# Moving the three-way split of the row maxima from VectorE to GpSimd, with maxima 27 units ahead

## The chip, the cores and the metric

The kernel runs on one core of a Trainium2 chip. The metric is the time of one execution on the device, in microseconds (us). A core has TensorE (PE in the profile; PEld is its weight load), VectorE (DVE), ScalarE (ACT), GpSimd (POOL) and SyncE (SP); here SP only issues transfers. Each engine runs its own list of instructions strictly in order and waits on semaphores that others raise.

## The reference, cut to what matters

Four sequences of 512 rows and 256 columns go through a cross attention with 16 heads of 16 columns, and then through a mixture of 32 experts (four chosen for each row) beside a shared feed-forward layer.

```python
x = x + attention(k=ctx, q=layernorm(x), v=ctx)      # softmax(q k^T / 4) v, 16 heads
x = x + experts(layernorm(x))                        # router, top 4 of 32, shared layer
```

The change lies in the attention. The softmax subtracts from each row of scores its maximum. This kernel computes every score matrix twice: once with queries on the partitions, to find the maxima, and once with keys on the partitions, for the exponentials. The maxima enter the second product as three extra rows of the query operand, each a bf16 number, whose sum is the negated float32 maximum.

## The kernel before

**Units, groups, slots.** The attention is cut into 256 units (head and quarter of 128 rows). Sixteen units make a group (four heads, `UNITS` = 16), sixteen groups make the whole, four groups a batch. All engines walk the same `slots()`, from -31 to 260. I call the position in a batch of 64 slots its place. In slot s:

- PE makes the score product of unit s (L666, `s_bank`, called S here), then the product for the maxima of unit s + `AHEAD` (L678, `m_bank`, called M), every fourth slot the four products with the values (L692), and then whatever `stage_plan` has put in that slot: projections of keys (K) and queries (Q), transposes and so on, all through one bank, `misc`.
- ACT takes the exponential of S (L880) and then the stages of the slot before.
- DVE reduces M to a column of `mx` (L1267), then splits maxima, then its stages, among them YT at place 7 of every group (L1175 and L1177, the division by the softmax's sums), the statistics of the norms, and the routing steps after slots 115 and 179.

There are three banks each for S and M, so M can be three units ahead of the reductions.

**The maxima's way.** When the sixteen reductions of group g are done, `split_maxima` makes the three parts on DVE: a cast to bf16 (L1130), the rest (L1132), in the next slot its cast (L1134), the last rest (L1136), and the 32x32 transposes into `mturn` (L1139). That is in slots 16g - 9 and 16g - 8. SP then moves the three rows in four transfers into the query operand (`shift_rows`, L512), placed in SP's list by `ROW_SLOT` at slot 16g - 7. PE waits for them ahead of S of slot 16g (`shift`).

**What else stands in SP's list.** `store_parts` (L482) of a projection, which waits until its three-way split is finished; on ACT a projection's two copies, and for batches 1 to 3 on GpSimd the three operations of `split_projection` (L410 to L412). After K's second half (slot 59 of a batch) also `load_ctx` (L450). Then the copies of the split operands, `stack_block` (L504). Within one slot, the stages' transfers are issued ahead of `shift_rows`.

**GpSimd's list.** `split_projection`, `values`, `norm_scaling` (L1029, L1030, four of L1042, and a bias L1023) and from slot 133 on the indirect transfers of tokens (`scatter_tokens`, L1054), one every three slots in the order of the list. GpSimd does not wait for slots: it runs its list as fast as the semaphores allow.

Of the kernel before, what the change touches and what calls it, by code (L numbers as in the profile page):

```python
# [56 lines left out]
BG = H // GH  # L57
UNITS = QT * GH
ALL = GROUPS * UNITS
AHEAD = 25  # L60
LAG = 3
S_BANKS, M_BANKS = 3, 3
P_RING = 8
# [15 lines left out]
def stage_plan():  # L79

    at = {}

    def put(slot, name, *arg):
        at.setdefault(slot, []).append((name, *arg))


    for u, stage in enumerate((("K", 0, 0), ("NT", 0, 0), ("NT", 0, 1), ("Q", 0, 0), ("K", 0, 1), ("Q", 0, 1))):  # L90
        put(-AHEAD - 6 + u, *stage)
    for u, stage in ((-25, ("NT", 1, 0)), (-23, ("NT", 1, 1)), (-20, ("K", 1, 0)), (-16, ("K", 1, 1)),
                     (-11, ("Q", 1, 0)), (-4, ("Q", 1, 1))):
        put(u, *stage)
    for b in range(2, B):
        s = UNITS * BG * (b - 1)
        for u, name, c in ((-32, "NT", 0), (-29, "NT", 1), (-16, "K", 0), (-5, "K", 1), (-2, "Q", 0), (3, "Q", 1)):
            put(s + u, name, b, c)
    for g in range(GROUPS):
        if g + 1 < GROUPS:  # L100
            put(UNITS * (g + 1) + 6, "YT", g)
    for b in range(B - 1):
        s = UNITS * BG * (b + 1)
        for u, name, c in ((11, "AT", 0), (14, "AT", 1), (19, "WC", 0), (27, "WC", 1),
                           (43, "XT", 0), (46, "XT", 1), (51, "LG", 0), (64, "RK", 0)):
            put(s + u, name, b, c)
    return at
# [43 lines left out]

NORM_SLOTS = {(1, 0): FIRST_SLOT, (1, 1): FIRST_SLOT + 3}
for _b in range(2, B):
    NORM_SLOTS[(1, _b)] = UNITS * BG * (_b - 1) - 45
for _b in range(B - 1):
    NORM_SLOTS[(2, _b)] = UNITS * BG * (_b + 1) + 29
NORM_NO = {k: n for n, k in enumerate(sorted(NORM_SLOTS, key=NORM_SLOTS.get))}
# [5 lines left out]
    return (which, b) in ((1, 0), (2, B - 1))  # L163


ROW_SLOT = {UNITS * g - AHEAD + UNITS + 2: g for g in range(GROUPS)}
QUARTERS = P // 32


# [17 lines left out]
def build(nc, x, ctxn, ctxT, wkT, wqT, wcT, bk, bq, bc, rwT, rb, sgT, suT, sdT, wall, out):  # L187
# [4 lines left out]
    with ExitStack() as ctx:  # L192
# [6 lines left out]
        def sem(name):  # L199
            return ctx.enter_context(nc.semaphore(name))  # L200
# [133 lines left out]
        v_rdy = sem("v_rdy")  # L334
        m_full = sem("m_full")
        m_done = sem("m_done")
        msp = sem("msp")
        shift = [sem(f"shift{i}") for i in range(2)]
        s_full = sem("s_full")
# [627 lines left out]
        def _(pool):  # L967
# [11 lines left out]
                                    pattern=[[-1, P]], channel_multiplier=1))  # L979
            pool.tensor_copy(identb[:, :], ident[:, :]).then_inc(idents, 2)  # L980
            link(pool.memset(minus_half[:, :], -0.5))
            link(pool.memset(zeros[:, :], 0.0))
            pool.nop().then_inc(zero_rdy, 1)
            for i in range(2):
# [41 lines left out]
            def norm_scaling(which, b):  # L1026
# [20 lines left out]
                if which == 1:  # L1047
                    add_bias(b)

            def scatter_tokens(n):  # L1050

                t, j = divmod(n, TOPK)
                pool.wait_ge(slots_rdy, t // QT + 1)
                pool.indirect_dma_start(slot_rows, bass.IndirectOffsetOnAxis(ap=slot_i[:, n:n + 1], axis=0),  # L1054
                                        xrow[:, t, :], None).then_inc(scattered, 16)

            for s in slots():
                if s == 2:
                    constants()
                if s in SCATTER_SLOTS:  # L1060
                    scatter_tokens(SCATTER_SLOTS.index(s))
                for (which, b), slot in NORM_SLOTS.items():
                    if s == slot + (QT // 2 + 1) * norm_gap(which, b):
                        norm_scaling(which, b)
                for name, *arg in STAGES_AT.get(s, ()):
                    if name in ("K", "Q") and arg[0]:
                        split_projection(pool, link, arg[0], name, arg[1])
                    if (name, *arg) == ("K", 0, 1):
                        values(0)
                    if (name, *arg) == ("K", 1, 1):  # L1070
                        values(1)
                b, u = divmod(s, UNITS * BG)
                if u == LAG + 4 and b >= 1 and b + 1 < B:
                    values(b + 1)
# [34 lines left out]
        def _(dve):  # L1109
# [7 lines left out]
                dve.wait_ge(dchain, chain[0])  # L1117

            dve.memset(ones[:, :], 1.0).then_inc(ones_rdy, 1)
            link(dve.memset(msplit[:, :, :], 0.0))  # L1120

            def split_maxima(g, step):

                m = mx[:, g % 2, :].rearrange("p (t j) -> p t j", t=QT)
                r = mres[:, :].rearrange("p (t j) -> p t j", t=QT)
                if step == 0:
                    dve.wait_ge(m_done, UNITS * (g + 1))
                    if g:
                        dve.wait_ge(msp, g)
                    link(dve.tensor_copy(msparts[0], m))  # L1130
                elif step == 1:
                    link(dve.tensor_tensor(r, m, msparts[0], ALU.subtract))  # L1132
                elif step == 2:
                    link(dve.tensor_copy(msparts[1], r))  # L1134
                else:
                    link(dve.tensor_tensor(msparts[2], r, msparts[1], ALU.subtract))  # L1136
                    if g:
                        dve.wait_ge(shift[(g - 1) % 2], 16 * QUARTERS * ((g - 1) // 2 + 1))
                    dve.transpose(mturn[:, :].rearrange("p (q t) -> p t q", t=QT), msplit[:, :, :]).then_inc(msp, 1)  # L1139

            def norm_scaling(which, b):
                done = norm1 if which == 1 else norm2
# [117 lines left out]
            for s in slots():  # L1260
                n = s + AHEAD
                if 0 <= n < ALL:
                    g, b, h, t, j = unit(n)
                    if n % UNITS == 0 and g >= 2:
                        dve.wait_ge(msp, g - 1)
                    dve.wait_ge(m_full, n + 1)
                    dve.tensor_reduce(mx[:, g % 2, t * GH + j:t * GH + j + 1], m_bank[n % M_BANKS][:, :], AX.X, ALU.max,  # L1267
                                      negate=True).then_inc(m_done, 1)
                g, u = divmod(n - UNITS, UNITS)
                if 0 <= g < GROUPS and u < 2:  # L1270
                    split_maxima(g, 2 * u)
                    split_maxima(g, 2 * u + 1)
                for st in STAGES_AT.get(s - 1, ()):
                    stage(*st)
                    if st[0] in ("K", "Q") and st[1] == 0:
                        split_projection(dve, link, 0, st[0], st[2])
                for (which, b), slot in NORM_SLOTS.items():
                    for t in range(QT):
                        if s == slot + t // 2 * norm_gap(which, b):
                            norm_statistics(which, b, t)  # L1280
                for b, slot in ROUTE_SLOT.items():
                    if s == slot + 1:
                        route_sub(b)
                    for step in range(ROUTE_STEPS):
                        if s == slot + 4 + step:
                            route(b, step)
                    for step in range(PLACE_STEPS):
                        if s == slot + 15 + step:
                            place(b, step)
# [157 lines left out]
```

## Time and profile before

| | us |
|---|---|
| median of 3 runs (lowest, highest) | 590.96 (590.49, 591.6) |
| the profiled execution | 590.17 |
| its span, first to last instruction | 588.4 |
| PE busy | 524.9 (89%) |
| DVE busy | 383.2 (65%) |
| ACT busy | 311.5 (53%) |
| GpSimd busy | 291.0 (49%) |
| mean granted TensorE clock | 0.947 of full speed |

The attention with its slots takes from 34 us to 321 us of the span; the shared layer, the experts and the sum of their outputs follow. A row of the timeline begins with its start and its duration in us; [.. <- ..] at its end is the idle time of the engine just before it and what ended it. SPq rows are transfers as SP issues them.

### The profile page before, as it was taken

The page shows a single profiled execution, that of the slowest core. Times are in us where ns is not written, and L with a number is a line of the kernel's source. Part 1 is how long each engine was busy: PE and PEld are TensorE (multiplying, and loading weights), DVE is VectorE, ACT ScalarE, POOL GpSimd, SP SyncE. Part 2 cuts the span into 40 slices and gives each one's busy share as a digit, 9 for nine tenths or more (in the row PEclk, how much of TensorE's full clock was granted, in tenths as well). Part 3 has the DMA queues.
Part 4 walks back from the last instruction along what each step waited for, and adds up shares of the span by engine and source line. Part 5 has one row for each costly group of instructions (what it writes and reads, how often), then busy time and mean ns, then how long its engine had stood idle before and what let it go on. Part 6 is the DMA issues. An engine that isn't in the chain of part 4 may idle for free. (4 is left out here: it accounts for less than half of the span.)

```text
span 588.4 us, 11245 instructions
## 1 busy us (share of the span) xinstructions
PE 524.9 (89%) x2811; PEld 302.7 (51%) x2812; DVE 383.2 (65%) x1222; ACT 311.5 (53%) x641; POOL 291.0 (49%) x379
## 2 busy tenths in 40 slices
PE   2777899999999888989998898989999999999965
PEld 0232223334343233423423555549999999999643
DVE  2477797768968778788775237336666666666374
ACT  1222566675665655646577212127777777778100
POOL 4545350160813473503352047725777777777283
PEclk9587899998999898988999999999999999999978
DMA  9575262037300178101101994864555556554693
GB/s 218 175 232 170 83 154 55 29 116 171 82 2 29 55 230 214 59 1 40 55 18 41 399 436 174 283 212 139 175 167 178 175 161 181 169 175 145 220 412 128
DMA packets 60104, 90.57 MB, mean 154 GB/s; under 512 B 8262, under 2 KB 50854, under 8 KB 59558
## 3 DMA queue, kind: packets, MB, share of 16 engines
q1 hardware_dynamic: 50214, 66.69, 37.1%
q0 software_dynamic: 7680, 21.37, 10.1%
q10 hardware_dynamic: 2176, 2.10, 1.0%
q8 instruction: 16, 0.26, 0.2%
q14 instruction: 18, 0.15, 0.1%
HBM read 55.56 MB, written 34.28 MB: 153 GB/s over the span
## 5 line engine op out<-in xcount | busy, mean ns | idle before, releaser
L1267 DVE TENSOR_REDUCE mx<-m_bank 128x1 f32<-128x512 f32 x256 | 164.2, 681 | 52.7 <-PE m_bank L678 51.6
L880 ACT ACTIVATE weights<-s_bank 128x512 f32<-128x512 f32 x256 | 141.7, 603 | 89.9 <-PE s_bank L666 89.2
L678 PE MATMUL m_bank<-weights 96*128 96x512 bf16 x256 | 103.5, 410 | 17.8 <-DVE mx L1267 14.1
L1093 POOL DMA_INDIRECT choice_rows<-late,dest_k x96 | 94.3, 982 | 33.4 <-POOL dest_k L1085 22.4
L666 PE MATMUL s_bank<-weights 99*128 99x512 bf16 x256 | 99.8, 398 | 8.0 <-DMA weights<-mturn 6.9
L785 PE MATMUL m_bank<-late,early 128*128 128x128 f32 x768 | 102.9, 278 | 0.0
L785 PEld LDWEIGHTS m_bank<-late,early 128*128 128x128 f32 x768 | 94.7, 194 | 0.3 <-issue 0.2
L1054 POOL DMA_INDIRECT slot_rows<-xrow,slot_i x64 | 62.5, 977 | 47.6 <-DVEq L1258 28.1
L692 PE MATMUL o_bank<-weights 128*32 128x512 f32 x512 | 71.3, 631 | 0.0
L678 PEld LDWEIGHTS m_bank<-weights 96*128 96x128 bf16 x256 | 29.6, 116 | 65.7 <-DVE mx L1267 44.1
L666 PEld LDWEIGHTS s_bank<-weights 99*128 99x128 bf16 x256 | 26.1, 103 | 69.6 <-ACT weights L880 31.8
L1383 DVE TENSOR_TENSOR late<-m_bank,late 128x128 f32<-128x128 f32 x96 | 28.0, 292 | 49.1 <-ACT late L922 49.0
L911 ACT COPY early<-weights 128x512 f32 x96 | 58.3, 609 | 1.4 <-DVE early L1354 1.4
L898 ACT ACTIVATE early<-s_bank 128x512 f32<-128x512 f32 x16 | 9.6, 597 | 79.4 <-PE m_bank L728 79.4
L410 POOL TENSOR_TENSOR early<-early 128x512 f32<-128x512 f32 x12 | 13.9, 1158 | 73.9 <-ACT early L849 73.9
L1029 POOL TENSOR_SCALAR rstd<-mv 128x4 f32<-128x4 f32 x8 | 1.9, 234 | 92.5 <-DVE mv L1164 92.5
L607 PE MATMUL misc<-early,late 128*128 128x512 f32 x64 | 38.2, 727 | 10.1 <-DMA early<-in_ctxT 6.4
L1354 DVE TENSOR_TENSOR early<-m_bank,early 128x512 f32<-128x512 f32 x16 | 11.0, 689 | 45.7 <-ACT early L898 39.6
L1372 DVE COPY late<-s_bank 128x256 f32<-128x256 f32 x96 | 40.2, 418 | 0.3 <-PE s_bank L775 0.3
L775 PE MATMUL s_bank<-ident,late 128*128 128x128 f32 x192 | 37.0, 275 | 2.1 <-DMA late<-slot_rows 2.0
L775 PEld LDWEIGHTS s_bank<-ident,late 128*128 128x128 f32 x192 | 27.1, 142 | 12.5 <-DVE early L1354 2.8
L932 ACT ACTIVATE late<-s_bank,chosen 128x256 f32<-128x256 f32 x48 | 22.8, 474 | 16.7 <-DVE chosen L1386 11.2
(158 smaller groups left out, 765.5 us busy)
## 6 DMA issues: line engine op xcount, KB each, us to landing
late<-slot_rows SPq DMA_DIRECT2D x96, 134.0 KB
weights<-in_wall SPq DMA_DIRECT2D x4, 3072.0 KB, 21.4
weights<-parts SPq DMA_DIRECT2D x36, 256.0 KB, 4.9
weights<-choice_rows SPq DMA_DIRECT2D x16, 512.0 KB, 11.8
parts<-early SPq DMA_DIRECT2D x16, 384.0 KB, 2.6
slot_rows<-zeros SPq DMA_DIRECT2D x33, 134.0 KB
weights<-parts SPq DMA_DIRECT2D x24, 128.0 KB, 2.5
early<-in_ctxT SPq DMA_DIRECT2D x4, 512.0 KB, 4.7
```

Of the source, the lines that this page charges most:

```text
L607: mm = pe.matmul(misc[:, :], w[:, i, c * P:(c + 1) * P], act[:, i, :], start=i == 0, stop=i == C - 1)
L666: pe.matmul(s_bank[s % S_BANKS][:, :], ks[b % 2][0:ROWS, h, t * P:(t + 1) * P], qs[b % 2][0:ROWS, h, :], start=True, stop=True).then_inc(s ...
L678: pe.matmul(m_bank[n % M_BANKS][:, :], qs[b % 2][0:SHIFT_ROW, h, t:T:QT], ks[b % 2][0:SHIFT_ROW, h, :], start=True, stop=True).then_inc(m_ ...
L692: mm = pe.matmul(o_bank[0][32 * j:32 * (j + 1), :], vaug[b % 2][:, t, h + j, :], expo[(first + j) % P_RING], start=t == 0, stop=t == QT - 1)
L775: mm = pe.transpose(s_bank[r % 2][:, i * P:(i + 1) * P], xg[:, r, i * P:(i + 1) * P], ident[:, :])
L785: mm = pe.matmul(m_bank[q][:, a * P:(a + 1) * P], gate_up[q][:, 2 * i + a, :], xT[q][:, i, :], start=i == 0, stop=i == C - 1)
L880: act.activation(expo[s % P_RING], s_bank[s % S_BANKS][:, :], ACT.Exp, scale=SCALE).then_inc(exp_done, 1)
L911: act.copy(gate_up[r % 2], weights[:, bass.ds(w, 2 * C * EH)].rearrange("p (c n) -> p c n", c=2 * C))\
L1054: pool.indirect_dma_start(slot_rows, bass.IndirectOffsetOnAxis(ap=slot_i[:, n:n + 1], axis=0), xrow[:, t, :], None).then_inc(scattered, 16)
L1093: pool.indirect_dma_start(choice_rows, bass.IndirectOffsetOnAxis(ap=dest_k[r][:, 0:1], axis=0), yo[:, r, :], None).then_inc(z_out[r], 16)
L1267: dve.tensor_reduce(mx[:, g % 2, t * GH + j:t * GH + j + 1], m_bank[n % M_BANKS][:, :], AX.X, ALU.max, negate=True).then_inc(m_done, 1)
L1372: dve.tensor_copy(xT[r % 2], s_bank[r % 2][:, 0:D].rearrange("p (c t) -> p c t", c=C)).then_inc(x_rdy, 1)
```

## The change

The split's four operations go from DVE to GpSimd, at slot 16g - 11, as soon as the group's reductions are done. DVE keeps only the transposes, and does them five slots later in its own counting (slot 16g - 6), after a wait for GpSimd's parts. `AHEAD` grows from 25 to 27. SP's four transfers move to slot 16g - 5. The norms of batches 2 and 3 are placed seven slots earlier and the stages of batch 1's projections one or two. The clearing of `msplit` goes to GpSimd too.

```diff
-AHEAD = 25
+AHEAD = 27
...
-    for u, stage in ((-25, ("NT", 1, 0)), (-23, ("NT", 1, 1)), (-20, ("K", 1, 0)), (-16, ("K", 1, 1)),
+    for u, stage in ((-27, ("NT", 1, 0)), (-25, ("NT", 1, 1)), (-22, ("K", 1, 0)), (-17, ("K", 1, 1)),
...
-    NORM_SLOTS[(1, _b)] = UNITS * BG * (_b - 1) - 45
+    NORM_SLOTS[(1, _b)] = UNITS * BG * (_b - 1) - 52
...
-ROW_SLOT = {UNITS * g - AHEAD + UNITS + 2: g for g in range(GROUPS)}
+TURN_GAP = 5
+ROW_SLOT = {UNITS * g - AHEAD + UNITS + TURN_GAP + 1: g for g in range(GROUPS)}
...
+            def split_maxima(g):
+
+                m = mx[:, g % 2, :].rearrange("p (t j) -> p t j", t=QT)
+                r = mres[:, :].rearrange("p (t j) -> p t j", t=QT)
+                pool.wait_ge(m_done, UNITS * (g + 1))
+                if g:
+                    pool.wait_ge(msp, g)
+                link(pool.tensor_copy(msparts[0], m))
+                link(pool.tensor_tensor(r, m, msparts[0], ALU.subtract))
+                link(pool.tensor_copy(msparts[1], r))
+                pool.tensor_tensor(msparts[2], r, msparts[1], ALU.subtract).then_inc(msp_parts, 1)
...
+                g, u = divmod(s + AHEAD - UNITS, UNITS)
+                if u == 0 and 0 <= g < GROUPS:
+                    split_maxima(g)
...
+            def turn_maxima(g):
+
+                dve.wait_ge(msp_parts, g + 1)
+                if g:
+                    dve.wait_ge(shift[(g - 1) % 2], 16 * QUARTERS * ((g - 1) // 2 + 1))
+                dve.transpose(mturn[:, :].rearrange("p (q t) -> p t q", t=QT), msplit[:, :, :]).then_inc(msp, 1)
...
-                if 0 <= g < GROUPS and u < 2:
-                    split_maxima(g, 2 * u)
-                    split_maxima(g, 2 * u + 1)
+                if 0 <= g < GROUPS and u == TURN_GAP:
+                    turn_maxima(g)
```

Three places in the engines' lists show what this moves. The first is DVE between the reductions of slot 39 and the turn of group 3, before (RECIPROCAL and the row after it are YT):

```order
L1267 TENSOR_REDUCE mx<-m_bank 128x1 x15
L1130 CAST msplit<-mx 128x4x4
L1132 TENSOR_TENSOR mres<-mx,msplit 128x16
L1175 RECIPROCAL den<-misc 128x16
L1177 TENSOR_TENSOR late<-misc,den 128x4x64
L1267 TENSOR_REDUCE mx<-m_bank 128x1
L1134 CAST msplit<-mres 128x4x4
L1136 TENSOR_TENSOR msplit<-mres,msplit 128x4x4
L1139 STREAM_TRANSPOSE mturn<-msplit 128x4x32
```

The same place in DVE's list after the change:

```order
L1272 TENSOR_REDUCE mx<-m_bank 128x1 x13
L1180 RECIPROCAL den<-misc 128x16
L1182 TENSOR_TENSOR late<-misc,den 128x4x64
L1272 TENSOR_REDUCE mx<-m_bank 128x1 x3
L1144 STREAM_TRANSPOSE mturn<-msplit 128x4x32
```

Four small operations are gone, and between YT and the transposes stand three reductions where there was one.

The second place is SP's list from the rows of group 3 on, through the stages K (slots 48 and 59) and Q of batch 2, before (`parts<-early` is `store_parts`, `weights<-mturn` is `shift_rows`):

```order
L512 DMA weights<-mturn 3x4x128 x4
L482 DMA parts<-early 128x3x512
L512 DMA weights<-mturn 3x4x128 x4
L482 DMA parts<-early 128x3x512
L450 DMA early<-in_ctxT 128x2x512
L482 DMA parts<-early 128x3x512 x2
L504 DMA weights<-parts 16x16x512
```

And after:

```order
L514 DMA weights<-mturn 3x4x128 x4
L484 DMA parts<-early 128x3x512 x2
L452 DMA early<-in_ctxT 128x2x512
L514 DMA weights<-mturn 3x4x128 x4
L484 DMA parts<-early 128x3x512 x2
L506 DMA weights<-parts 16x16x512 x2
```

The rows of group 4 stood ahead of the store of K's second half and of the load of the next context; now they stand behind both. The same store has moved ahead of the rows of group 8.

The third place is GpSimd's list near the attention's end, from the last norm within it, before:

```order
L1029 TENSOR_SCALAR rstd<-mv 128x4
L1030 TENSOR_TENSOR rstd<-rstd,minus_half 128x4
L1042 TENSOR_SCALAR xrow<-xres,mv,rstd 128x256 x4
L1054 DMA slot_rows<-xrow,slot_i 69760x268 x6
L1029 TENSOR_SCALAR rstd<-mv 128x4
```

And after:

```order
L1033 TENSOR_TENSOR rstd<-rstd,minus_half 128x4
L1045 TENSOR_SCALAR xrow<-xres,mv,rstd 128x256 x4
L1069 DMA slot_rows<-xrow,slot_i 69760x268
L1060 CAST msplit<-mx 128x4x4
L1061 TENSOR_TENSOR mres<-mx,msplit 128x16
L1062 CAST msplit<-mres 128x4x4
L1063 TENSOR_TENSOR msplit<-mres,msplit 128x4x4
L1069 DMA slot_rows<-xrow,slot_i 69760x268 x5
```

The split of the last group stands behind the whole norm and one indirect transfer.

## Rows read from the trace of the kernel before

**Rows 1.** Groups by line, DVE, attention: busy us, mean ns, idle before

```profile
L1267 DVE TENSOR_REDUCE mx<-m_bank 128x1 f32<-128x512 f32 x256 | 164.2, 681 | 52.7 <-PE m_bank L678 51.6 <-DVE slot_i L1257 0.3
...
L1130 DVE CAST msplit<-mx 128x16 bf16<-128x16 f32 x16 | 5.1, 319 | 0.0
...
L1134 DVE CAST msplit<-mres 128x16 bf16<-128x16 f32 x16 | 3.5, 219 | 0.0
```

**Rows 2.** Timeline of DVE, group 3: start us, duration us, instruction

```profile
95.56 0.69 DVE L1267 TENSOR_REDUCE mx<-m_bank 128x1 f32<-128x512 f32 x1 [1.07 <-PE m_bank L678]
96.17 0.16 DVE L1130 CAST msplit<-mx 128x16 bf16<-128x16 f32 x1
...
96.58 0.26 DVE L1175 RECIPROCAL den<-misc 128x16 f32<-128x16 f32 x1
...
97.21 0.68 DVE L1267 TENSOR_REDUCE mx<-m_bank 128x1 f32<-128x512 f32 x1
...
98.22 0.47 DVE L1139 STREAM_TRANSPOSE mturn<-msplit 128x128 bf16<-128x128 bf16 x1
```

**Rows 3.** Timeline of PE, the first S of group 3

```profile
102.86 0.39 PE L666 MATMUL s_bank<-weights 99*128 99x512 bf16 x1 [0.55 <-DMA weights<-mturn]
```

**Rows 4.** Timeline of DVE, the split of group 5

```profile
129.22 1.15 DVE L1130 CAST msplit<-mx 128x16 bf16<-128x16 f32 x1
130.41 0.94 DVE L1132 TENSOR_TENSOR mres<-mx,msplit 128x16 f32<-128x16 f32 x1
```

**Rows 5.** Timeline of POOL at the same time

```profile
129.18 1.16 POOL L412 TENSOR_TENSOR early<-early 128x512 bf16<-128x512 f32 x1
130.28 1.04 POOL L993 COPY weights<-early 128x1024 f32<-128x1024 f32 x1
```

**Rows 6.** Windows: length, busy of PE, PEld, DVE, ACT, POOL, granted clock, DMA

```profile
129.50:132.90 3.40, 1.78 (x12) 0.40 (x11) 3.26 (x7) 1.49 (x3) 1.82 (x2) 1.00 0.48 149
132.90:136.30 3.40, 3.40 (x11) 1.57 (x10) 3.22 (x7) 1.59 (x4) 0.00 (x0) 0.50 0.15 48
```

**Rows 7.** Timeline of SP, around the rows of group 4

```profile
114.60 2.95 SPq L512 DMA_DIRECT2D weights<-mturn  x4
121.14 0.37 SPq L482 DMA_DIRECT2D parts<-early  x1
121.56 0.48 SPq L450 DMA_DIRECT2D early<-in_ctxT  x1
```

**Rows 8.** Timeline of POOL, last operation of K's split, batch 2

```profile
119.96 1.16 POOL L412 TENSOR_TENSOR early<-early 128x512 bf16<-128x512 f32 x1
```

**Rows 9.** Timeline of PE, the first S of group 4

```profile
120.45 0.38 PE L666 MATMUL s_bank<-weights 99*128 99x512 bf16 x1
```

**Rows 10.** Timeline of PE, the first S of group 0

```profile
60.58 0.38 PE L666 MATMUL s_bank<-weights 99*128 99x512 bf16 x1 [2.73 <-DMA weights<-mturn]
```

**Rows 11.** Timeline of SP, the store of K's second half, batch 3

```profile
190.75 5.67 SPq L482 DMA_DIRECT2D parts<-early  x2
```

**Rows 12.** Timeline of PE, the second S of group 8

```profile
194.37 0.59 PE L666 MATMUL s_bank<-weights 99*128 99x512 bf16 x1
```

**Rows 13.** Timeline of POOL, the last norm within the attention

```profile
298.62 0.23 POOL L1029 TENSOR_SCALAR rstd<-mv 128x4 f32<-128x4 f32 x1 [13.39 <-DVE mv L1164]
298.94 1.04 POOL L1030 TENSOR_TENSOR rstd<-rstd,minus_half 128x4 f32<-128x4 f32 x1
300.08 4.85 POOL L1042 TENSOR_SCALAR xrow<-xres,mv,rstd 128x256 f32<-128x256 f32 x4
305.76 1.10 POOL L1054 DMA_INDIRECT slot_rows<-xrow,slot_i  x1 [0.83 <-POOL xrow L1042]
```

**Rows 14.** Timeline of SP, the rows of group 15 and the weights' load

```profile
305.87 2.92 SPq L512 DMA_DIRECT2D weights<-mturn  x4
323.29 0.81 SPq L550 DMA_DIRECT2D weights<-in_wall  x2
```

**Rows 15.** Timeline of PE, the first S of group 15

```profile
309.90 0.82 PE L666 MATMUL s_bank<-weights 99*128 99x512 bf16 x3 [0.41 <-DMA weights<-mturn]
```

More of the change, by code:

```diff
@@ L336, in build @@
         m_done = sem("m_done")
+        msp_parts = sem("msp_parts")
         msp = sem("msp")
@@ L981, in _ @@
             link(pool.memset(minus_half[:, :], -0.5))
+            link(pool.memset(msplit[:, :, :], 0.0))
             link(pool.memset(zeros[:, :], 0.0))
@@ L1119, in _ @@
             dve.memset(ones[:, :], 1.0).then_inc(ones_rdy, 1)
[L1120 to L1139, printed above, removed]
+            def turn_maxima(g):
[3 more added lines that the diff above has]
+                dve.transpose(mturn[:, :].rearrange("p (q t) -> p t q", t=QT), msplit[:, :, :]).then_inc(msp, 1)
             def norm_scaling(which, b):
```

## The prediction

> **What bounds the kernel now.** I looked first at which engine waits for which in the attention, since nothing else is touched. DVE's 256 reductions are its largest item (164.2 us), yet DVE stood idle 51.6 us ahead of them, waiting for PE [rows 1]. So over the whole stage DVE is not the bound, and time taken off it counts only where it is late. Then I read the timeline group by group, from S to S. One chain decides in most groups: the reductions, the turn on DVE, SP's four transfers, and the first S of the next group. In group 3 the reduction of slot 39 starts at 95.56, the split takes its first part at 96.17, YT follows at 96.58, a reduction at 97.21, the turn at 98.22 [rows 2], and the S that needs the rows starts at 102.86, having waited for nothing but them [rows 3]. From the end of the turn (98.69) to S are 4.2 us, of SP's issues and the transfers' latency. What the change is worth is read from that chain: when does the turn end, when can SP issue, and when can GpSimd deliver.
>
> **Part 1: the split leaves DVE, and the turn comes two slots later.** In a plain group the new order on DVE is reduction, YT, three reductions, turn. A reduction takes 0.61 of DVE's time (95.56 to 96.17), YT 0.63 (96.58 to 97.21) [rows 2]. So the turn starts at 95.56 + 0.61 + 0.63 + 3 x 0.61 = 98.63 instead of 98.22: 0.4 later. The four operations removed and the two reductions added nearly cancel, and S follows 4.2 us behind the turn as before. PE reaches that S earlier, since the split no longer holds up the reductions and with them PE's M products, but it only waits longer. Six groups (1, 3, 7, 11, 13, 14) are of this kind: 6 x 0.4 = **+2.4 us**. Bounds: 0, if the lag of DVE ahead of the turn shrinks as much, and +3.5 with ten groups.
>
> **Part 2: waits of DVE's split for GpSimd go.** In group 5 the cast takes 1.15 and the subtraction 0.94 [rows 4], where they take 0.16 and 0.2 in group 3 [rows 2]. Each starts just behind a GpSimd operation (129.18 for 1.16, 130.28 for 1.04) and ends with it [rows 5]. Over the sixteen groups the first cast's mean is 319 ns and the second's 219 [rows 1]: 16 x 0.155 + 16 x 0.055 = 3.4 us over what they cost undisturbed, and 0.8 for the subtraction, 4.2 in all, nearly all of it in groups 5 and 9. After the change GpSimd's own list delivers the parts there about 1.3 us behind its last projection operation, in time for the turn. Less 2 x 0.4 for the turn's place, and with no half clock right behind (rows 6 show full clock, then 0.50 for the 3.4 us in which PE catches up): **-3.3 us**. Bounds: -5, and -2 if only the second half of each wait was on the path.
>
> The Trainium skill, SBUF — State Buffer, section "Who interferes with whom", says that GpSimd and a VectorE cast or an operation with two SBUF inputs lock one another out of a shared port pair for a whole instruction. By that rule the -3.3 is real, and the transposes, one SBUF input, stay free of it; if the long casts had another reason, the term would be 0 and the sum 3.3 higher.
>
> **Part 3: routing.** Behind slots 115 and 179 DVE has a routing step in nearly every slot and is the late engine. Four operations of about 0.2 (96.17 to 96.58 are two of them [rows 2]) less: 0.8 us each. In group 12 this counts: **-0.8 us**. In group 8 it is swallowed by part 4.
>
> **Part 4: SP's list.** SP waits in order. The four transfers of group 4 now stand behind the store of K's second half and the load of the next context. Before, they were issued at 114.60, and the store at 121.14, the load at 121.56 [rows 7], because the store waits for GpSimd's split, which ends at 119.96 + 1.16 = 121.12 [rows 8]. So the rows of group 4 can be issued at 121.56 + 0.48 = 122.1 at the earliest, and S starts 4.1 later (4.0 from the first issue to S in group 15 [rows 14, 15], 4.2 from the turn in group 3), at 126.2, where it started at 120.45 [rows 9]: **+5.8 us**, during which PE has nothing else, since S is next in its list. Behind them are queued on SP the stores of Q and the operand blocks; nobody needs those soon. After an idle time that long I expect the clock to fall from 2.4 to 1.2 GHz: it did behind a stretch in which PE was busy for 1.78 of 3.4 us, and stayed at 0.50 for the next 3.4 [rows 6]. That costs half of these, as PE is late there: **+1.7 us**. Group 8 has the same exchange. Its store comes at 190.75 [rows 11], so the rows go at 191.2 and S starts at 195.3. But PE stood idle there anyway, waiting for the routing mask until the second S started at 194.37 [rows 12]; that S now follows at about 195.6, or 0.5 earlier because DVE and so the projection are less late: **+1.0 us** (0.7 to 1.3). Bounds for part 4: +5 if the projection reaches GpSimd a us earlier, and +11 if the store and the load, which are large and just ahead on the same queues, delay the small rows, and a second stretch at half clock follows.
>
> **Part 5: GpSimd's list.** For group 15 the split stands behind the norm and one indirect transfer. They run to 305.76 + 1.10 = 306.86 [rows 13], while the old split was over and SP issued at 305.87 [rows 14]. The four small operations on GpSimd are not in the trace. Nearest from below is DVE's 0.2 each (0.8 together); from above the power function on 128x4, 1.14 from start to start (298.94 to 300.08), 4.6 together; the scaling of the same 128x4, 0.32 from start to start (298.62 to 298.94), gives 1.3 [rows 13], and I take it, as it is a simple operation of nearly this size. Then the parts are there at 308.2, the turn ends at 308.7, S starts 4.1 later at 312.8 instead of 309.90 [rows 15]: **+2.9 us** (2.4 to 6.2). PE's idle time of 3.5 us lets the clock fall, at a place where ACT paces: half of 1.7, **+0.9 us**. The split at place 21 of a batch stands behind the norm moved there; it comes out about even with the turn, 0 to +0.4.
>
> The Trainium skill, GPSIMD Engine Reference, section "4.1 Engine selection", puts elementwise work on VectorE, since GpSimd is about twice as slow with two inputs. By that rule, as an estimate, the four would take 2 x 0.17 x 4 = 1.4 instead of 1.3, and the sum would be 0.1 higher; the rule speaks against the change only where GpSimd is late, as in group 15.
>
> **Part 6: the prologue and the end.** The two units more ahead of S of group 0 fit into the 2.73 us for which PE waited there for SP [rows 10], which waited for a projection's store that still stands ahead: 0. After the attention every step hangs on its end (SP loads the expert weights at 323.29 [rows 14]), so a delay passes on whole.
>
> **Part 7: the clock at the other waits.** In a plain group like group 3 PE waits 0.55 ahead of S [rows 3]; with the 0.4 of part 1 and the 0.8 by which the split held PE up, that becomes about 1.7. Some such wait may bring half clock for 3.4 us, 1.7 each; one that is there now may go. I take **+1.3** net; bounds -2 and +7.
>
> **Sum.** 2.4 - 3.3 - 0.8 + 5.8 + 1.7 + 1.0 + 2.9 + 0.9 + 1.3 = 11.9. The profiled execution took 590.17 with its span of 588.4; 590.17 + 11.9 = 602.1, **602 us**. The median of the three runs is 590.96, 0.8 above that execution, within what I leave open.
>
> **Rivals.**
>
> *Faster: the relief of DVE carries and the lists don't hold.* If GpSimd finishes K's split before the turn of group 4, and the norm before the last split, parts 4 and 5 vanish, and with a clock that doesn't fall in the routing stretches another 1.7 goes: 2.4 - 3.3 - 1.6 - 1.7 = -4.2, **586 us**. For it: DVE is busy 3.26 of 3.4 us in a stretch where PE idles [rows 6]. Against it: it needs K's split over by 120.45 - 4.1 - 0.9 = 115.4, and it ended at 121.12 [rows 8], paced by PE and ACT, which the change doesn't hurry. Chance 0.06.
>
> *About the same.* The store's wait shrinks to one or two us, and parts 2, 3 and 7 pay: 590.2 + 11.9 - 7.5 - 4 = **590.6 us**. It needs the same as above by half. Chance 0.06.
>
> *Slower, but less: the loss on SP is absorbed.* While PE waits for group 4, DVE and ACT empty their lists and the projections of Q run ahead, so that group 5 makes up some: half of part 4 comes back, and no drop of the clock is added. 602 - 4.2 - 1.3 = **596.5 us**. Chance 0.18.
>
> *Slower by the clock.* Each plain group's longer wait brings half clock: five of them, 5 x 1.7 = 8.5 instead of 1.3: **609 us**. For it: in the stretch ahead of the half clock of rows 6 PE had waited for about as long. Against it: there it had waited in several places, not in one. Chance 0.12.
>
> *The change doesn't do what it says: DVE now waits for GpSimd.* If the four operations take 4.6 instead of 1.3, the turn is late in groups 2, 5, 9, 11 and 15, by 3 or less each: 602 + 10 = **612 us**. Chance 0.04.
>
> My forecast has the rest, 0.54.
>
> **Range and chances.** The range reaches from 595 to 609, to the case with part of the loss absorbed and to the one with the clock: 0.54 + 0.18 + 0.12 less their tails, some 0.8. Runs of this kernel tell a difference of 0.2% (1.2 us) from none. Slower by more: 0.54 + 0.18 + 0.12 + 0.04 = 0.88. Within: 0.06. Faster: 0.06.
>
> **What would show it.** In the timeline of SP, the rows of group 4 issued right behind a store and a load, near 122, and PE idle 5 to 6 us with the wait put down to `mturn`; the same near 191 at group 8. At the end, GpSimd's four operations behind an indirect transfer and S of group 15 some 3 us after the one before it. In plain groups the distance from S to S grows by 0.4, with PE's wait ahead of it over 1.5. DVE's small operations of 1 us gone. I am wrong if the rows of group 4 leave SP before K's store, if plain groups get shorter, or if GpSimd's four operations take more than 2 us.

## The result, and the profile after

| | before | after |
|---|---|---|
| median of the runs, us | 591.18 | 611.8 |
| lowest, highest | 590.49, 591.6 | 604.79, 613.89 |
| the profiled execution | 590.17 | 610.68 |
| its span | 588.4 | 608.9 |
| mean granted clock of TensorE | 0.947 | 0.934 |
| PE, DVE, GpSimd busy | 524.9, 383.2, 291.0 | 526.3, 371.7, 303.9 |

The changed kernel takes 1.0326 times as long, 95% interval [1.0278, 1.0375]: about 19 us more by that ratio, 20.6 by the medians and 20.5 between the two profiled executions. I had forecast 11.9, and the range ended at 609. The ratio leaves out the execution of 613.89 us, which counts as slow, while the medians are over all executions.

All of it is in the attention. S of group 0 starts at 60.32 (before 60.58 [rows 10]), the last S at 341.0 (before 320.6), and what follows is as long as it was. The groups of DVE, by line over the attention (busy us, mean ns, idle before), answer to [rows 1]; this view begins at 60 us and has 229 of the 256 reductions and 15 of the 16 turns:

```profile
L1272 DVE TENSOR_REDUCE mx<-m_bank 128x1 f32<-128x512 f32 x229 | 148.3, 681 | 76.8 <-PE m_bank L680 75.5 <-DVE slot_i L1262 0.8
...
L1144 DVE STREAM_TRANSPOSE mturn<-msplit 128x128 bf16<-128x128 bf16 x15 | 6.8, 456 | 3.5 <-POOL msplit L1063 3.5
```

DVE is less busy and idles more: over all 256 reductions 82.3 us, where it was 52.7. It waited for GpSimd's parts once, 3.5 us. The loss is at PE; this is one line of the page's costliest groups:

```profile
L668 PE MATMUL s_bank<-weights 99*128 99x512 bf16 x256 | 103.0, 411 | 35.0 <-DMA weights<-mturn 34.3
```

34.3 us of waiting for the rows of the maxima. Where it lies is seen in three timelines. A plain group, DVE and then PE [rows 2, 3]:

```profile
97.15 0.69 DVE L1272 TENSOR_REDUCE mx<-m_bank 128x1 f32<-128x512 f32 x1 [1.00 <-PE m_bank L680]
97.76 0.25 DVE L1180 RECIPROCAL den<-misc 128x16 f32<-128x16 f32 x1
98.04 0.42 DVE L1182 TENSOR_TENSOR late<-misc,den 128x256 f32<-128x256 f32 x1
98.38 1.88 DVE L1272 TENSOR_REDUCE mx<-m_bank 128x1 f32<-128x512 f32 x3
100.17 0.46 DVE L1144 STREAM_TRANSPOSE mturn<-msplit 128x128 bf16<-128x128 bf16 x1
...
104.80 0.39 PE L668 MATMUL s_bank<-weights 99*128 99x512 bf16 x1 [1.74 <-DMA weights<-mturn]
```

The turn starts 3.02 us behind the start of the reduction ahead of YT, where part 1 said 3.07, and PE waits 1.74, where part 7 said about 1.7. But that reduction itself starts 1.6 us later than before (97.15 for 95.56), and 3.4 us at half clock, from 88.6 to 92.0, lie ahead of it. Group 4: SP, then PE [rows 7, 9]:

```profile
124.58 0.37 SPq L484 DMA_DIRECT2D parts<-early  x1
124.98 0.49 SPq L452 DMA_DIRECT2D early<-in_ctxT  x1
125.52 2.96 SPq L514 DMA_DIRECT2D weights<-mturn  x4
...
129.97 0.61 PE L668 MATMUL s_bank<-weights 99*128 99x512 bf16 x1 [5.92 <-DMA weights<-mturn]
```

The turn ended at 118.35. Its rows leave SP at 125.52, behind the store and the load, and S starts 4.45 later. Group 15: GpSimd, SP, PE [rows 13 to 15]:

```profile
313.50 4.83 POOL L1045 TENSOR_SCALAR xrow<-xres,mv,rstd 128x256 f32<-128x256 f32 x4
319.16 1.10 POOL L1069 DMA_INDIRECT slot_rows<-xrow,slot_i  x1 [0.83 <-POOL xrow L1045]
320.28 0.20 POOL L1060 CAST msplit<-mx 128x16 bf16<-128x16 f32 x1
320.57 0.22 POOL L1061 TENSOR_TENSOR mres<-mx,msplit 128x16 f32<-128x16 f32 x1
320.86 0.20 POOL L1062 CAST msplit<-mres 128x16 bf16<-128x16 f32 x1
321.14 0.22 POOL L1063 TENSOR_TENSOR msplit<-mres,msplit 128x16 bf16<-128x16 f32 x1
...
321.89 2.92 SPq L514 DMA_DIRECT2D weights<-mturn  x4
...
325.94 0.82 PE L668 MATMUL s_bank<-weights 99*128 99x512 bf16 x3 [3.29 <-DMA weights<-mturn]
```

Both places look as foretold. What the forecast had too small stands in the windows behind them (length, busy of PE, PEld, DVE, ACT, POOL, granted clock, DMA) [rows 6]:

```profile
122.70:126.10 3.40, 1.36 (x5) 0.30 (x3) 0.69 (x1) 1.75 (x3) 2.16 (x3) 1.00 0.18 59
126.10:129.50 3.40, 0.00 (x0) 0.00 (x0) 0.00 (x0) 0.00 (x0) 2.52 (x3) 0.50 0.73 214
129.50:132.90 3.40, 2.93 (x10) 0.92 (x14) 1.53 (x3) 1.77 (x3) 0.00 (x0) 0.50 0.34 116
132.90:136.30 3.40, 3.40 (x12) 0.91 (x5) 1.24 (x2) 1.13 (x3) 0.00 (x0) 0.50 0.00 0
136.30:139.70 3.40, 3.40 (x18) 1.14 (x16) 1.50 (x3) 1.72 (x4) 0.00 (x0) 0.99 0.00 0
...
324.10:327.50 3.40, 1.56 (x11) 0.37 (x11) 0.00 (x0) 1.14 (x3) 2.79 (x3) 1.00 0.34 123
327.50:330.90 3.40, 3.40 (x19) 3.00 (x15) 0.00 (x0) 1.56 (x3) 0.08 (x1) 0.50 0.12 43
330.90:334.30 3.40, 3.40 (x15) 1.08 (x15) 0.87 (x3) 1.77 (x4) 0.00 (x0) 0.50 0.00 0
334.30:337.70 3.40, 3.40 (x16) 1.44 (x16) 1.65 (x9) 1.36 (x3) 0.00 (x0) 0.50 0.00 0
```

The clock goes to 1.2 GHz for 10.2 us at each of the two places, not for 3.4. At group 4 the first 3.9 of them still lie in the wait and 6.4 behind it; at group 15 all of them lie behind it, in products. From the first S to the last the stretches at half clock add up to 49 us; before they were 24.

From S to S, group by group, the delay against the kernel before is +1.9 at group 3, +9.5 at group 4, +10.2 at group 7, +13.5 at group 8, +13.7 at group 14, +16.0 at group 15 and +20.4 at the last S. So three places carry it: group 4, group 8, and group 15 with its tail. Between groups 8 and 14 gains and losses of 0.3 to 2.4 us a group cancel; the 10.2 us at half clock that the kernel before had there, from 259.2, are not in the changed kernel.

### The profile page after: what moved, and what is told of

It is laid out like the page before. It is cut to its first block and busy times, and to the rows that moved or that the text cites. A ratio compares the mean times of both kernels' runs of the same rounds, so it can differ in the third digit from the quotient of the medians.

```text
span 608.9 us, 11228 instructions
## 1 busy us (share of the span) xinstructions
PE 526.3 (86%) x2811; PEld 305.5 (50%) x2812; DVE 371.7 (61%) x1157; ACT 311.7 (51%) x641; POOL 303.9 (50%) x444
## 5 line engine op out<-in xcount | busy, mean ns | idle before, releaser
L1272 DVE TENSOR_REDUCE mx<-m_bank 128x1 f32<-128x512 f32 x256 | 165.0, 681 | 82.3 <-PE m_bank L680 80.9
L668 PE MATMUL s_bank<-weights 99*128 99x512 bf16 x256 | 103.0, 411 | 35.0 <-DMA weights<-mturn 34.3
L787 PE MATMUL m_bank<-late,early 128*128 128x128 f32 x768 | 101.6, 275 | 0.0
L787 PEld LDWEIGHTS m_bank<-late,early 128*128 128x128 f32 x768 | 93.4, 192 | 0.3 <-issue 0.2
L694 PE MATMUL o_bank<-weights 128*32 128x512 f32 x512 | 72.9, 643 | 0.0
```

The source lines that it names most:

```text
L668: pe.matmul(s_bank[s % S_BANKS][:, :], ks[b % 2][0:ROWS, h, t * P:(t + 1) * P], qs[b % 2][0:ROWS, h, :], start=True, stop=True).then_inc(s ...
L694: mm = pe.matmul(o_bank[0][32 * j:32 * (j + 1), :], vaug[b % 2][:, t, h + j, :], expo[(first + j) % P_RING], start=t == 0, stop=t == QT - 1)
L787: mm = pe.matmul(m_bank[q][:, a * P:(a + 1) * P], gate_up[q][:, 2 * i + a, :], xT[q][:, i, :], start=i == 0, stop=i == C - 1)
```

## The experiments

Times are medians. The kernel before was run again beside each set of experiments, so runs of different sets are compared by their ratios to it; 0.01 of ratio is 5.9 us. A difference between two of these ratios is known to some 3 us, or 4 where both have four runs. S(n) is the S of slot n.

| run | median us | ratio to before, 95% interval |
|---|---|---|
| after | 611.8 | 1.0326 [1.0278, 1.0375] |
| e1 rows first | 595.68 | 1.0050 [1.0014, 1.0086] |
| e2 before, rows late | 604.53 | 1.0192 [1.0138, 1.0245] |
| e3 last split on VectorE | 605.53 | 1.0208 [1.0152, 1.0264] |
| e4 products in every wait | 599.45 | 1.0114 [1.0061, 1.0168] |
| e5 = e1 + e3 | 588.17 | 0.9962 [0.9924, 0.9999] |
| e6 gap 3 + e3 | 583.48 | 0.9883 [0.9820, 0.9946] |
| e7 = e5 + products | 582.17 | 0.9840 [0.9788, 0.9892] |
| e8 split on VectorE ahead of the turn | 598.60 | 1.0136 [1.0084, 1.0187] |
| e9 split on VectorE, old places | 593.65 | 1.0026 [0.9986, 1.0065] |
| e10 the tables alone | 587.22 | 0.9940 [0.9901, 0.9979] |
| e11 = e6 + products | 579.48 | 0.9793 [0.9737, 0.9849] |
| e12 products at groups 4 and 15 | 605.97 | 1.0240 [1.0179, 1.0301] |

**e1: SP's order undone in the changed kernel.**

```diff
             for s in slots():
+                if s in ROW_SLOT:
+                    shift_rows(ROW_SLOT[s])
                 for name, *arg in STAGES_AT.get(s, ()):
...
-                if s in ROW_SLOT:
-                    shift_rows(ROW_SLOT[s])
```

> The changed kernel with one edit: in a slot that has both, SP's list holds the mturn row transfers ahead of K's or Q's stores, as it did before the change. Theory A (SP's order is the largest loss, as predicted in part 4): S of groups 4 and 8 no longer waits some 5 us for its rows, so S(64) comes 7 to 10 us earlier and the last S 9 to 11 us earlier; 601 to 603 us. Rival B (the late turn alone holds S up, whatever the order): waits of 4 us stay ahead of groups 4 and 8, 608 us or more.

Measured: 0.0276 of ratio less, 16 us, more than theory A had. SP now issues the rows of group 4 right behind the turn and the store six us later:

```profile
120.46 2.95 SPq L514 DMA_DIRECT2D weights<-mturn  x4
126.66 0.37 SPq L484 DMA_DIRECT2D parts<-early  x1
127.08 0.48 SPq L452 DMA_DIRECT2D early<-in_ctxT  x1
```

Rival B falls: the store takes its place behind the rows and nobody misses it. From S to S the changed kernel is slower than e1 by 9.2 us at group 4 (6.1 up to its S, 3.0 behind it), by 6.4 at group 8 and by 3.5 at groups 10 and 11, where its wait is 3.17 for 2.27 and 6.8 us at half clock follow; the rest is -2.2. The wait ahead of group 15 stayed (3.29 us), with 13.7 us of half clock behind it.

**e2: SP's order alone, in the kernel before.**

```diff
-ROW_SLOT = {UNITS * g - AHEAD + UNITS + 2: g for g in range(GROUPS)}
+ROW_SLOT = {UNITS * g - AHEAD + UNITS + 4: g for g in range(GROUPS)}
```

> The kernel before with one edit: the mturn row transfers stand two slots later in SP's list, which puts those of groups 4 and 8 behind K's stores; the split stays on VectorE at its old slots. Theory A: this edit alone brings back most of the loss, a wait of 4 to 6 us ahead of groups 4 and 8 and lower clock behind them, +8 to +11 us, 599 to 602 us. Rival B (split on GpSimd and the later turn carry the loss): within 3 us of the kernel before, 591 to 594 us.

Measured: ratio 1.0192, 11 us; its 604.5 are above theory A's 602. One number in one table gives more than half of the loss, with VectorE's split untouched:

```profile
123.20 0.49 SPq L450 DMA_DIRECT2D early<-in_ctxT  x1
123.73 2.96 SPq L512 DMA_DIRECT2D weights<-mturn  x4
...
128.32 0.61 PE L666 MATMUL s_bank<-weights 99*128 99x512 bf16 x1 [6.04 <-DMA weights<-mturn]
```

From S(64) to S(80) it needs 21.2 us, where the kernel before needs 18.0: 3.2 more behind the wait, with 10.2 us at half clock from within the wait on and 3.4 more further on, where the kernel before has 3.4 in all.

**e3: the last group's split back on VectorE.**

```diff
-                if u == 0 and 0 <= g < GROUPS:
+                if u == 0 and 0 <= g < GROUPS - 1:
                     split_maxima(g)
...
             def turn_maxima(g):
-                dve.wait_ge(msp_parts, g + 1)
+                if g < GROUPS - 1:
+                    dve.wait_ge(msp_parts, g + 1)
+                else:
+                    (waits for the group's reductions and the last turn, and the split's four operations, on dve)
```

> The changed kernel with the split of group 15 alone put back on VectorE, right ahead of its turn, so that it no longer stands behind the normalisation and the indirect transfer in GpSimd's list. Theory A: the wait of 3.3 us ahead of group 15 goes, and the low clock behind it with it: 5 to 7 us, 605 to 607 us. Rival B (only the wait goes, the low clock comes anyway): 3 us, 608.5 to 609.5 us. Rival C (another wait is late next there): under 1 us.

Measured: 0.0118 less, 7 us; by the medians 6.3, in the range of theory A. PE waits 0.54 ahead of group 15, and the last S comes 10.70 us behind S(240), as before (10.70), where the changed kernel needs 15.06.

```profile
325.92 0.82 PE L668 MATMUL s_bank<-weights 99*128 99x512 bf16 x3 [0.54 <-DMA weights<-mturn]
```

So the tail at half clock costs 4.4 us, more than the wait that brings it (2.9 over before).

**e4: the waits kept, PE busy in them.** Ahead of the wait, PE makes products whose result S overwrites.

```diff
+                    if s >= S_BANKS:
+                        pe.wait_ge(exp_done, s - S_BANKS + 1)
                     if s % UNITS == 0:
+                        for _ in range(FILL.get(g, 6)):
+                            pe.matmul(s_bank[s % S_BANKS][:, :], (S's operands without the three rows), start=True, stop=True)
                         pe.wait_ge(shift[g % 2], 16 * QUARTERS * (g // 2 + 1))
-                    if s >= S_BANKS:
-                        pe.wait_ge(exp_done, s - S_BANKS + 1)
```

> The changed kernel with every wait left as long as it is, but TensorE does not stand idle in it: ahead of the wait for each group's rows it computes products whose results S overwrites (28, 22, 14 and 16 of them ahead of groups 4, 8, 10 and 15, none ahead of group 0, 6 elsewhere). Theory C (the clock that the waits cost was sized too low: about 13 us of the 20 us lost, not 3.9): the granted clock stays at 1.00 through the stretch of the score products, and 8 to 13 us come back, 599 to 604 us. Rival D (the waits alone cost, the clock's share is the 4 us that were predicted, and some added products overrun their wait): 608 to 612 us.

Measured: 0.0212 less, 12.5 us, with nothing earlier on SP or GpSimd. The rows of group 4 again leave 7.2 us behind the turn; but the window that starts in that wait is at full clock throughout (timeline of PE, in which 25 of the 28 products were recorded, then the window):

```profile
123.79 5.56 PE L669 MATMUL s_bank<-weights 96*128 96x512 bf16 x25
129.19 0.38 PE L672 MATMUL s_bank<-weights 99*128 99x512 bf16 x1
```

```profile
126.10:136.30 10.20, 10.20 (x51) 3.88 (x49) 4.47 (x7) 4.79 (x10) 2.07 (x4) 1.00 0.29 90
```

From S(64) to S(80) it needs 15.87 us. Theory C holds in that the clock costs much more than my 3.9. Its 13 of 20 is too high a share for the change, though: the kernel before has half clock too, and e7 and e11 show what the same products bring where the long waits are gone.

**e5, e6, e7: both places mended.** e5 is e1 and e3 together; e6 has `TURN_GAP = 3` in place of 5 and the edit of e3; e7 is e5 with products (20 ahead of group 0, 10 ahead of group 10, 6 elsewhere).

> The changed kernel with both earlier edits: rows ahead of K's and Q's stores in SP's list, and group 15's split on VectorE. If these two are the places of the loss, the run without the first (595.7 us) loses its wait of 3.29 us ahead of group 15 and most of the 5.7 us by which its tail stretches: 587 to 590 us, at or below the kernel before. If something else in the changed kernel costs as well, 592 to 595 us.

> The changed kernel with TURN_GAP 3 in place of 5, and group 15's split on VectorE: the turn and the row transfers come two slots earlier, so that SP's list has the rows ahead of K's stores without a change of its rule, and the waits of 1.4 to 1.7 us ahead of groups 1 to 3 shrink. If the late turn costs beside the two places: 1 to 3 us under the run with both edits and a gap of 5, 584 to 588 us. If it is hidden: the same as that run.

> The changed kernel with both edits and with products in the waits that are left (20 ahead of group 0, 10 ahead of group 10, 6 elsewhere; S overwrites them), so that TensorE stands idle in none. Clock theory: the half-clock stretches of the score products that begin behind a wait for rows go (some 17 us in the run with the rows first up to group 3), and each microsecond of them is worth 0.2 to 0.4: 3 to 6 us under the run with both edits alone, 582 to 586 us. Rival (the fill costs as much as it brings): equal to it or up to 2 us above.

Measured: e5 0.9962, nominally below the kernel before. The two places are the loss: from after to e5 it is 21.5 us. e6 is below it by 0.0079 of ratio (4.7 us, while the intervals overlap): behind group 0, its waits for the rows are all under 1.2 us. I had expected 584 at the least. e7 is 0.0122 below e5, 7 us, a little more than expected, with no half clock in the attention behind slot 0. The rival of a fill that costs what it brings falls.

**e8 and e9: the whole split on VectorE in e5.** In e8 its four operations stand right ahead of the turn, in e9 in the old two slots, the second of them four slots ahead of it:

```diff
+                if 0 <= g < GROUPS and u < 2:
+                    split_on_vector(g, u)
                 if 0 <= g < GROUPS and u == TURN_GAP:
                     turn_maxima(g)
```

(e9; in e8 the four are the first in `turn_maxima`.)

> The changed kernel with the rows first and the whole split of every group on VectorE, right ahead of its turn: only the engine of the split differs from the run with both edits (for groups 0 to 14). Theory of part 2 of the prediction (GpSimd takes 1 us of work and VectorE's waits for the shared port off VectorE, 3.3 us in all, half of it felt): 1 to 4 us above that run, 590 to 593 us. Rival (VectorE's time there lies under other waits, or the ops cost the same on either engine): within 1 us of it.

> The changed kernel with the rows first and the split on VectorE again, but in its old two places (the last maximum's slot and the next) and the turn five slots behind, as in the changed kernel. Against the run with everything on VectorE right ahead of the turn (598.6 us) only the burst of four ops ahead of the turn is gone; against the run with both edits (588.2 us) only the engine differs. If the engine's time is the cause of the 10 us between those two: 596 to 599 us. If the burst ahead of the turn is: 588 to 591 us. The prediction's own terms for the engine (3.3 us) put it at 590 to 592 us.

Measured: e8 1.0136, e9 1.0026. My expectation for e8 was 6 us too low, since I had left out that four chained operations ahead of a late turn make it later. e9 takes that away: 6.5 us of the 10 were the burst, 3.8 are the engine, against the 3.3 + 0.8 of parts 2 and 3. So 593.65 lies between the ranges that I had named for one cause alone. The intervals of e5 and e9 just overlap, so the 3.8 is no better than a likely value; but its mechanism is plain in e9's trace. The operations with their shortest, median and longest duration in ns, then one long one in DVE's timeline beside GpSimd's:

```profile
L1147 DVE CAST msplit<-mx x16: 164/166/1106, 51.7 to 303.2; 128x16 bf16<-128x16 f32 x16
L1148 DVE TENSOR_TENSOR mres<-mx,msplit x16: 174/175/942, 52.3 to 303.4; 128x16 f32<-128x16 f32 x16
L1150 DVE CAST msplit<-mres x16: 164/165/2377, 53.9 to 303.9; 128x16 bf16<-128x16 f32 x16
```

```profile
83.58 2.38 DVE L1150 CAST msplit<-mres 128x16 bf16<-128x16 f32 x1
...
83.56 2.36 POOL L1025 TENSOR_TENSOR xres<-xres,bc_s 128x1024 f32<-128x1024 f32 x1 [0.19 <-POOL xrow L1044]
```

A cast of 0.165 takes 2.38 when it starts just behind GpSimd's addition of 2.36, and ends with it. The Trainium skill, SBUF — State Buffer, section "Who interferes with whom", says of VectorE's mode with two ports, which a cast can enter, that whoever issues first has the shared ports for its whole instruction and the other is blocked; these rows agree, and the transposes (450/451/456 ns in this trace) stay free of it, also the two that run beside a cast of 0.61 and a scaling of 1.22 us on GpSimd. Over their medians the split's operations on DVE add up to 7.8 us in e9, to 4.5 in the kernel before, where part 2 had 4.2, and to nothing in e5. So of 7.8 us about half was felt.

**e10: the tables alone.** Maxima 27 ahead and the slots that go with it, the split and turn of before. As they keep their distance to the reductions, the turn stands at slot 16g - 10, two slots earlier than before against the S that needs it.

> The tables of the changed kernel alone (maxima 27 units ahead, the stages' and normalisations' slots that go with it), with the split, the turn and the row transfers on VectorE and at the distances of the kernel before. If the loss were in these tables: 595 us or more. If they cost nothing or give a little (two slots more room for the turn): 587 to 591 us, the kernel before within 2 us; what the split's move then brings is this run less the run with a gap of 3.

Measured: 0.9940, a gain of 3.5 us, in which the two slots more room for the turn are included: behind group 0 PE waits for rows at group 10 alone. Nothing of the loss is here. Against e6, as that expectation set it out, the split's move brings 0.0057 of ratio, 3.4 us, near the 3.8 above; e6 has its turn two slots later, and the two intervals overlap.

**e11: a version that beats both.** e6 with products (18 ahead of group 0, 3 elsewhere).

> A version to beat both kernels: a gap of 3, group 15's split on VectorE, and products that S overwrites in the waits that are left (18 ahead of group 0, 3 elsewhere). Clock theory: of the 583.5 us of the same kernel without products, the low clock behind group 0 (6.8 us at half speed) goes, 1 to 3 us: 580 to 583 us. Rival (the wait ahead of group 0 lies at the start, where loads set the end, and the 3 products elsewhere, 0.6 us each, are not covered): 583.5 to 587 us.

Measured: 579.48 us, ratio 0.9793 [0.9737, 0.9849], a little better than expected. It keeps the split on GpSimd for fifteen groups and computes what the reference does; the added products change no output.

**e12: the clock at the two places the prediction named.**

> The changed kernel with products that S overwrites in two of its waits alone, 28 ahead of group 4 and 16 ahead of group 15: the two places where the prediction had a term for the clock (1.7 and 0.9 us). The waits stay as long. If those terms had the right size: 609 us or more, and S(64) to S(80) stays near 18 us, S(240) to the last S near 14. If the clock cost more there, as the stretches of 10.24 us at half speed say (from S(64) to S(80) 18.93 us in the changed kernel against 15.87 with products in every wait, from S(240) to the last S 15.06 against 10.69): both stretches shorten to under 16.5 and 11 us, and 5 to 8 us come back, 604 to 607 us. A gain below 3 us with both stretches short would say that the time is lost again before the end.

Measured: 0.0086 of ratio less than after, 5 us (5.8 by the medians). In its trace S(64) to S(80) takes 16.02 us (after 18.93) and S(240) to the last S 10.69 (after 15.06): 2.9 + 4.4 = 7.3 us, where the prediction had 1.7 + 0.9 = 2.6. The terms were mis-sized, not misplaced. That the time falls by 5 rather than 7.3 is within the scatter of its four runs (600.8 to 610).

## Why the forecast was short, point by point

| step | forecast | measured by |
|---|---|---|
| part 6; the tables, with the turn two slots earlier than before | 0 | e10: -3.5 |
| parts 1 and 7, the turn two slots later than before, four later than in e10 | 2.4 + 1.3 | e9 less e10: +5.1 |
| parts 2 and 3, the split off VectorE | -3.3 - 0.8 | e5 less e9: -3.8 |
| part 4, SP's list and its clock | 5.8 + 1.7 + 1.0 | after less e1: +16.3; e3 less e5: +14.5 |
| part 5, GpSimd's list and its clock | 2.9 + 0.9 | after less e3: +7.0; e1 less e5: +5.2 |

The column adds up in order, from the kernel before over e10, e9, e5 and e1 to the changed one: -3.5 + 5.1 - 3.8 + 5.2 + 16.3 = 19.3, the 0.0326 of the result. It must, as each row begins where the last one ended; only part 4 and, by e3, part 5 are larger than their uncertainty by much.

**Direction, places and chain: right.** The rows of group 4 left SP right behind the store and the load, at 125.5 for my 122.1 (the turn of group 3 was 1.9 us later already, GpSimd's split of K and with it the store 3.4). The wait ahead of S is 5.92 for "5 to 6". The split of group 15 stood behind one indirect transfer, and its S came with a wait of 3.29. e2 and e3 show each place by itself.

**The step that failed in part 4 and part 5: the clock's terms, 1.7 and 0.9.** I took from [rows 6] one stretch of 3.4 us at half clock and half of it as the price. Here half clock lasted 10.2 us, of which 6.4 lay behind the wait of group 4 and all behind that of group 15, and cost 2.9 and 4.4 us (e12). That is 0.45 and 0.43 us for each us of it behind the wait: a half, as a price, was nearly right, and the 3.4 us were what failed. For group 15 I had also halved the price because ACT paces there. It does not. The tail of e1, at half clock, and that of e5, at full clock, in windows (the fourth and the first busy time are ACT's and PE's):

```profile
309.20:322.90 13.70, 13.03 (x51) 5.88 (x55) 2.41 (x10) 5.70 (x12) 1.91 (x2) 0.50 0.09 31
```

```profile
307.00:317.30 10.30, 9.45 (x63) 4.03 (x67) 4.42 (x26) 8.44 (x18) 2.89 (x3) 1.00 0.15 54
```

At full clock ACT is busy 8.44 of 10.3 us and PE 9.45; from S(240) on PE waits for ACT for 0.5 us in all, ACT for PE's S for 2.4. At half clock ACT is busy 5.70 of 13.7 and PE 13.03. PE decides there, and the last S comes 16.36 us behind S(240), for 10.70.

**The step that failed in part 4 besides: group 8, +1.0.** I hid its wait behind the one for the routing mask that PE had there [rows 12], and gave it no term for the clock. The end of that wait is in these rows, of the kernel before and of e5:

```profile
193.63 0.43 DVE L1242 TENSOR_REDUCE mask<-mask 128x32 bf16<-128x160 bf16 x1
194.16 0.22 PE L651 MATMUL misc<-mask,before 128*128 128x128 bf16 x1 [2.34 <-issue]
```

```profile
193.61 0.42 DVE L1257 TENSOR_REDUCE mask<-mask 128x32 bf16<-128x160 bf16 x1
194.35 0.23 PE L653 MATMUL misc<-mask,before 128*128 128x128 bf16 x1 [1.19 <-ACT early L851]
```

S(127) starts at 190.71 in the first and at 192.12 in the second, so the mask is ready 3.35 us behind it before and 1.9 in e5, and 1.9 in the changed kernel too. The cover has shrunk, and the tables do most of that, as it is 2.1 in e10. But e2, whose cover is whole (3.3), loses there as well: its second S of group 8 comes 5.75 us behind S(127), for 3.66, and 6.8 us at half clock follow. From S(112) to S(144) SP's store costs 3.7 us with the old tables (e2 against the kernel before) and 6.5 with the new (e3 against e5), where I had 1.0. I had asked what hides the wait, but neither what the clock does behind it nor whether another part of the same change shortens the cover.

**Part 1: right in its own distance,** from the reduction ahead of YT to the turn, to 0.05 us. What it was to give was not: from S to S its six groups grew by 0.8, 1.9, -0.1, 1.3, 0.9 and 0.3 us, 5.1 in all, for 6 x 0.4. In group 3 the reduction came 1.6 us later, behind a stretch at half clock, which is a case of part 7. **Part 7** had the wait (1.7) right for groups 2 and 3; in the other plain groups it is 0.2 to 1.4. Its 1.3 can't be told from part 1, nor either from the tables: e9, which has them all, is 1.5 us above the kernel before, between -0.8 and +3.8 by its interval, for the 3.7 of parts 1, 6 and 7. **Parts 2 and 3: right in size** as far as the intervals tell; part 2's own terms, 4.2 less 0.8, give 3.4 and not 3.3. **Part 5's own operations** took 1.1 us to the last's end, for 1.3. By the Trainium skill, GPSIMD Engine Reference, section "4.1 Engine selection", the two with two inputs should take about twice VectorE's time; here they took 0.22 against its 0.17, so these rows, of 16 elements a partition, do not agree. The 1.4 in the prediction had the factor of two on all four, though two of them have one input.

**Part 6** had nothing for the prologue, and S of group 0 moved by -0.26, too little to be told from the scatter named at the end. The tables, with the earlier turn that they allow, gave 3.5 us in the batches behind it, a term that I did not have: in e10, S(144) comes 3.6 us and S(192) 7.1 us earlier against the kernel before, both counted from S(0). Whether the turn's two slots or the earlier norms bring that was not tried apart.

**The rivals.** "Slower by the clock", 609, was nearest in mechanism, but put the clock in the plain groups. Two of these did fall (3.4 us each, behind waits of 1.71 and 1.74 ahead of groups 2 and 3), the others not; most of the clock's cost sat at the long waits. DVE waiting for GpSimd, 612, came near in time and is false: DVE waited once. "Faster", 586, had the right size for what is left without the two lists: e5 is at 588.

## What to carry to other kernels

When an instruction is moved in one engine's list, write down what it now stands behind in every queue that it passes, SP's above all: here two slots in a table cost 14 to 16 us, and swapping two lines gives them back. Price an idle time of TensorE as the wait and the slow products behind it: here 5.9 us cost another 2.9, and 3.3 us another 4.4, because more of the half clock lay behind the shorter wait. Before a wait is called hidden, look whether the same change shortens what hides it.

## What was not expected of the hardware

- How long half clock lasts differs with little reason to be seen in the waits: 10.2 us at 5.92 (6.4 of them behind it) and behind 3.29, 6.8 behind 4.71 and 3.17, 3.4 behind 1.71. The wait of 3.29 was followed by 10.2 us in one kernel and by 13.7 in another (e1), and one of 2.22 in e12 by none.
- Overwritten products in the waits are worth 5 to 7 us even in kernels without long waits (e7 less e5, e11 less e6). They cost nothing that these runs show.
- One kernel's times scatter by more than a per cent, where the prediction had taken 0.2% (e5 583.98 to 592.89, e12 600.81 to 609.96), in part already at the start: S of group 0 came between 60.3 and 65.5 us in the thirteen new traces. The differences of S here are therefore counted from S(0) where kernels of different runs are compared with one another.
